# An edge histogram taken out of the attention turns and put beside the row gather

## The edit

The histogram is counted by node number with 47 high and 64 low digits instead of by owner and tile, in the gather stage and between the experts. Two blocks of 16 columns share a PSUM sum of 94 by 128, of which the two diagonal blocks are added by two matmuls at the end; the counts go through memory to the node layout. The two-level key lists keep 24 of each 128 columns, and then 32 of each 512, 512 in all. The owner rounds are cut in halves and begin one turn sooner. The experts have two PSUM banks for outputs instead of four, the target scores stand between batches of experts, and the clamped scores come after the last batch's differences.

```diff
-PART, KEEP = 128, 48
+PART, KEEP = 128, 24
 NPART = JG // PART
-KEPT = NPART * KEEP
+WIDE, MORE = 512, 32
+NWIDE = JG // WIDE
+KEPT = NPART * KEEP + NWIDE * MORE
 HOTS = KEPT // 16
+LO, HI = 64, 47
...
-            body(B - 3, 1, (N_SIX - N_TURN) // 2, 0, 2, "hist")
-            body(B - 2, 0, N_SIX // 2, 0, 1, "owner6")
-            body(B - 1, 1, N_SEVEN // 2, N_SEVEN % 2, 0, "owner7")
+            body(B - 3, 1, (N_SIX - N_TURN) // 2, 0, 2, True)
+            body(B - 2, 0, N_SIX // 2, 0, 1, True)
+            body(B - 1, 1, N_SEVEN // 2, N_SEVEN % 2, 0, True)
...
+            sp.wait_ge(counts_ready, 1)
+            sp.dma_start(count_rows.rearrange("(h l) a -> h (l a)", h=HI), counts[:, :]).then_inc(counts_out, 16)
+            sp.wait_ge(counts_out, 16)
+            sp.dma_start(node_counts[:, :], count_rows[0:M, :].rearrange("(t p) a -> t (p a)", p=P)).then_inc(counts_in, 16)
...
-                        if ahead and extra == "hist":
-
-                            pe.wait_ge(hot_ready, b * H + k + 1)
-                            for j in range(16):
-                                q = 32 * (j % 4)
-                                pe.matmul(ps[q:q + 32, 2, 384:384 + P], hot_tile[:, k % 2, :, j], hot_own[:, k % 2, 0:P, j],
-                                          start=(j < 4), stop=(j >= 12))
-                        elif extra == "owner6" and k == 0:
-                            pe.matmul(ps[0:P, 2, 384:384 + NT], clampT[:, 0:P], fold[:, :], start=True, stop=True)
...
+            def histogram(i, slot, first=False, last=False):
+
+                pe.wait_ge(hot_ready, i + 1)
+                for j in range(0, 16, 2):
+                    mm = pe.matmul(ps[0:2 * HI, 7, 0:2 * LO], hot_hi[:, slot, j:j + 2, :].rearrange("p j n -> p (j n)"),
+                                   hot_lo[:, slot, j:j + 2, :].rearrange("p j n -> p (j n)"),
+                                   start=(first and j == 0), stop=(last and j == 14))
+                mm.then_inc(hist_done, 1)
...
-                    mm = pe.matmul(ps[0:P, 4 + e, k * D:(k + 1) * D], hid[:, e, k * P:(k + 1) * P], w2s[:, e, :],
+                    mm = pe.matmul(ps[0:P, 4 + e % 2, k * D:(k + 1) * D], hid[:, e, k * P:(k + 1) * P], w2s[:, e, :],
...
+            early = HOTS - 1 - EARLY * EX
+            for i in range(early):
+                histogram(i, i % 2, first=(i == 0))
             with pe.Fori(0, B - 1) as b:
                 for e in range(EX):
                     pe.wait_ge(hid_ready, b * EX + e + 1)
                     hidden(b + 1, e)
                     outputs(b, e)
+                    histogram(b * EX + (early + e), (early + e) % 2)
+            histogram(HOTS - 1, (HOTS - 1) % 2, last=True)
+            pe.wait_ge(counts_sunk, 1)
+            for j in range(2):
+                mm = pe.matmul(ps[0:HI, 7, 256:256 + LO], eye[0:2 * HI, j * HI:(j + 1) * HI],
+                               clampT[0:2 * HI, j * LO:(j + 1) * LO], start=(j == 0), stop=(j == 1))
+            mm.then_inc(counts_folded, 1)
...
+            for r in range(MORE // 8):
+                at = NPART * KEEP + 8 * NWIDE * r
+                best = [kept[:, at + 8 * g:at + 8 * g + 8] for g in range(NWIDE)]
+                groups = [f_key[:, g * WIDE:(g + 1) * WIDE] for g in range(NWIDE)]
+                for g in range(NWIDE):
+                    did(v.max(best[g], groups[g]))
+                settle()
+                for g in range(NWIDE):
+                    did(v.match_replace(groups[g], best[g], groups[g], -1.0))
+                settle()
...
                 for q in range(OWN_PARTS):
                     did(v.max(best[q], quarters[q]))
                 settle()
+                yield
                 for q in range(OWN_PARTS):
                     did(v.match_replace(quarters[q], best[q], quarters[q], -1.0))
                 settle()
+                yield
...
-                        if extra == "hist":
-                            v.tensor_tensor(clampT[:, 0:P], ps[:, 2, 384:384 + P], clampT[:, 0:P], ALU.add).then_inc(hist_added, 1)
-                        elif extra == "owner6" and k == 0:
-                            did(v.tensor_copy(clamped[0:P, :], ps[0:P, 2, 384:384 + NT]))
                         maxima((b + 1) * H + k, k + 1 - 2 * (k % 2), 0)
-                        if extra == "hist":
-                            v.wait_ge(hist_added, b * H + k + 1)
                     elif kind in ("cut0", "cut1"):
                         cut_maxima(int(kind[3]), b + off)
                     elif kind == "extra":
-                        if extra == "hist":
-
-                            hot_block(b * H + k + 2, k % 2)
-                        else:
+                        if owners:
                             next(owner_work, None)
...
+            iota_ps = ps[:, 6, 128:128 + LO]
             did(v.tensor_copy(adst_ps, adst[0:P, :, :]))
+            did(v.tensor_copy(iota_ps, iota[:, 0:LO]))
...
+            def hot_group(i):
+
+                if i > 1:
+                    v.wait_ge(hist_done, i - 1)
+                js = slice(16 * i, 16 * i + 16)
+                v.tensor_tensor(hot_lo[:, i % 2, :, :], bc(lo_h[:, js], 2, [128, 16, LO]),
+                                bc(iota_ps[:, 0:LO], 1, [128, 16, LO]), ALU.is_equal)
+                v.tensor_tensor(hot_hi[:, i % 2, :, :], bc(hi_h[:, js], 2, [128, 16, HI]),
+                                bc(iota_ps[:, 0:HI], 1, [128, 16, HI]), ALU.is_equal).then_inc(hot_ready, 1)
...
-            for g in range(GH):
-                target_score(g)
-            v.sem_inc(y_copied, EX)
-            with v.Fori(0, EARLY) as b:
-                expert_outputs(b)
+            v.sem_inc(y_copied, 2)
+            early = HOTS - 1 - EARLY * EX
+            for i in range(early):
+                hot_group(i)
+            for b in range(EARLY):
+                for e in range(EX):
+                    expert_output(b, e)
+                    hot_group(early + b * EX + e)
+                if b % 2:
+                    target_score(b // 2)
+            hot_group(HOTS - 1)
+            target_score(GH - 1)
+            v.wait_ge(hist_done, HOTS)
+            v.tensor_copy(clampT[0:2 * HI, :], ps[0:2 * HI, 7, 0:2 * LO]).then_inc(counts_sunk, 1)
...
+            v.wait_ge(counts_turned, 1)
+            did(v.tensor_copy(clamped[0:P, :], ps[0:P, 7, 320:320 + NT]))
+            settle()
+            clamped_scores()
```

More of the change, by code:

```diff
@@ L84, in constants @@
     iota = np.broadcast_to(np.arange(512, dtype=np.float32), (128, 512))
-    fold = np.ascontiguousarray(np.tile(np.eye(32, dtype=np.float32), (4, 1))[:, :NT])
     scale = np.ones((128, 1), np.float32)
     scale[:64] = HD ** -0.5
-    hot = np.broadcast_to(np.arange(128, dtype=np.float32)[None, :, None], (128, 128, 16))
-    hot = np.ascontiguousarray(hot).astype(bf)
     lower = np.tril(np.ones((EX, EX), np.float32), -1)
     return {
-        "c_sel": sel.astype(bf), "c_ext": ext.astype(bf), "c_q_ones": q_ones, "c_fold": fold,
+        "c_sel": sel.astype(bf), "c_ext": ext.astype(bf), "c_q_ones": q_ones,
         "c_eye": eye, "c_eyeb": eye.astype(bf), "c_iota": np.ascontiguousarray(iota),
-        "c_scale": scale, "c_hot": hot,
+        "c_scale": scale,
         "c_part": RANKS * np.arange(128, dtype=np.float32)[:, None],
@@ L103, in graph_transformer_block @@
                             w_gat, att_vec, w1, b2, w2, gat_src, gat_dst,
-                            c_sel, c_ext, c_q_ones, c_fold, c_eye, c_eyeb, c_iota, c_scale, c_hot, c_part, c_lower,
+                            c_sel, c_ext, c_q_ones, c_eye, c_eyeb, c_iota, c_scale, c_part, c_lower,
                             out):
@@ L119, in graph_transformer_block @@
         upper_rows = nc.dram_tensor("upper_rows", (P * SPLIT, RES), F32, kind="Internal").ap()
+        count_rows = nc.dram_tensor("count_rows", (HI * LO, 1), F32, kind="Internal").ap()
         last_edges = nc.dram_tensor("last_edges", (L * 128, 1), F32, kind="Internal").ap()
@@ L143, in graph_transformer_block @@
         q_ones = sb("q_ones", [128, 1])
-        fold = sb("fold", [128, NT])
         eye = sb("eye", [128, 128])
@@ L148, in graph_transformer_block @@
         qk_scale = sb("qk_scale", [128, 1])
-        hot = sb("hot", [128, 128, 16], BF16)
         part = sb("part", [128, 1])
@@ L218, in graph_transformer_block @@
         kept = big[:, 7, 0:KEPT]
-        kept_i, low_i, code_i = (big[:, k, 0:KEPT].bitcast(I32) for k in (0, 1, 2))
+        kept_i, low_i, code_i, node_i = (big[:, k, 0:KEPT].bitcast(I32) for k in (0, 1, 2, 4))
         no_count, kept_real = big[:, 3, 0:KEPT], big[:, 5, 0:KEPT]
[L221 to L224, removed]
+        lo_h = sb("lo_h", [128, KEPT], BF16)
+        hi_h = sb("hi_h", [128, KEPT], BF16)
+        hot_lo = sb("hot_lo", [128, 2, 16, LO], BF16)
+        hot_hi = sb("hot_hi", [128, 2, 16, HI], BF16)
         lane_list = sb("lane_list", [128, CAP])
@@ L249, in graph_transformer_block @@
         clampT = sb("clampT", [128, 128])
```

(88 more changed lines are left out.)

## What the kernel has to compute

```python
h = h + attention(layernorm(h))                      # 8 batches, 8 heads
x = layernorm(h)
g = (x.reshape(M, D) @ W_gat).reshape(M, 4, 4)
e = leaky_relu(a_src[src] + a_dst[dst])              # 262144 edges + self loops
ee = exp(e - segment_max(e, dst)[dst])
agg = segment_sum(g[src] * ee / segment_sum(ee, dst)[dst], dst)
scores = layernorm(agg).mean(heads)                  # -> top 2 of 4 experts
out = sum(gate[e] * (gelu(x @ W1[e] + b1[e]) @ W2[e] + b2[e]) for e in range(4))
h = h + out
```

## Baseline

| what | before |
|---|---|
| time, median of 3 | 686.82 us (686.01 to 687.51) |
| profiled execution | 682.8 us, span 681.0 us |
| TensorE busy | 430.1 us (63%) |
| VectorE busy | 447.5 us (66%) |
| ScalarE busy | 266.1 us (39%) |
| GpSimd busy | 327.3 us (48%) |
| chain that ended last | POOL 26%, PE 26%, DVE 20%, issue 17%, ACT 5%, DMA 5% |

### Profiler output for the unedited kernel

How to read it: one execution, slowest core, us unless ns; L and a number is a source line. 1 busy time by engine, 2 the same in 40 slices (tenths; PEclk the granted TensorE clock), 3 DMA queues, 4 the chain that set the end, 5 groups by cost and what they waited for, 6 DMA issues and landing times.

```text
span 681.0 us, 8599 instructions
## 1 busy us (share of the span) xinstructions
PE 430.1 (63%) x2665; PEld 256.6 (38%) x2665; DVE 447.5 (66%) x1099; ACT 266.1 (39%) x536; POOL 327.3 (48%) x313
## 2 busy tenths in 40 slices
PE   2999999326677777777777754868099990003000
PEld 1565568213333434343434432336077770003000
DVE  8999993657386878787878799936911117205095
ACT  1977750043545454546464533445033220002022
POOL 2677777587778777400000000000577777775403
PEclk9999995555568798979897767655555555555555
DMA  7200000000000000100000000001101001481002
GB/s 258 59 1 1 0 1 2 12 1 0 2 2 2 3 3 2 32 0 0 0 0 2 2 1 1 1 0 12 9 9 8 8 9 7 81 37 30 8 0 46
DMA packets 20736, 11.11 MB, mean 16 GB/s; under 512 B 15951, under 2 KB 19371, under 8 KB 20445
## 3 DMA queue, kind: packets, MB, share of 16 engines
q0 software_dynamic: 9712, 1.91, 5.4%
q1 hardware_dynamic: 10653, 8.62, 4.5%
q10 hardware_dynamic: 336, 0.18, 0.1%
HBM read 6.67 MB, written 3.91 MB: 16 GB/s over the span
## 4 chain that ended last, share of the span: by engine, by line
POOL 26%; PE 26%; DVE 20%; issue 17%; ACT 5%; DMA 5%; POOLq 1%; DVEq 0%; ACTq 0%
POOL state L605 14%; POOL last_edges L554 10%; PE ps L801 6%; PE ps L809 6%; DVE negmax L1391 5%; PE ps L748 5%; PE ps L728 2%; POOL ends L612 2%; DMA node_rows<-tab 1%; DMA state<-node_rows,src_idx 1%; DVE hot_own L1204 1%; PE ps L716 1%; ACT big L992 1%; DVE clampT L1429 1%; DVE member L1080 1%
## 5 line engine op out<-in xcount | busy, mean ns | idle before, releaser
L605 POOL DMA_INDIRECT state<-node_rows,src_idx x96 | 94.4, 984 | 226.5 <-DMA node_rows<-tab 197.6
L594 POOL DMA_INDIRECT exchange<-lane_list,slot_i x104 | 114.3, 1099 | 32.5 <-issue 31.2
L554 POOL DMA_INDIRECT last_edges<-member x72 | 75.9, 1054 | 38.0 <-issue 21.6
L860 PE MATMUL ps<-w2s,tok_x 128*125 128x64 f32 x192 | 43.6, 402 | 72.4 <-ACT tok_x L1024 53.9
L1391 DVE TENSOR_REDUCE negmax<-ps 125x3 f32<-125x1125 f32 x64 | 84.3, 1323 | 5.0 <-PE ps L779 4.8
L860 PEld LDWEIGHTS ps<-w2s,tok_x 128*125 128x125 f32 x192 | 47.1, 332 | 89.4 <-ACT tok_x L1024 54.1
L801 PE MATMUL ps<-hot_own,hot_tile 128*32 128x125 bf16 x768 | 54.3, 414 | 27.7 <-DVE negmax L1391 24.4
L992 ACT ACTIVATE big<-ps 125x1125 f32<-125x1125 f32 x40 | 44.4, 1109 | 64.1 <-PE ps L809 64.0
L809 PE MATMUL ps<-big 64*125 64x375 bf16 x192 | 53.9, 396 | 19.7 <-DVE negmax L1391 15.2
L1204 DVE TENSOR_TENSOR hot_own<-own_h,hot 128x2000 bf16<-128x2000 bf16 x50 | 59.7, 1194 | 1.1 <-DVE h L1384 1.1
L898 ACT ACTIVATE state<-ps 64x375 f32<-64x375 f32 x112 | 53.6, 478 | 15.6 <-PE ps L670 14.0
(11 more groups left out here) (292 smaller groups left out, 878.9 us busy)
## 6 DMA issues: line engine op xcount, KB each, us to landing
exchange<-lane_list,slot_i POOLq DMA_INDIRECT x104
state<-node_rows,src_idx POOLq DMA_INDIRECT x96, 2.4
last_edges<-member POOLq DMA_INDIRECT x72, 2.1
big<-in_gat_dst SPq DMA_DIRECT2D x1, 1024.0 KB, 6.8
big<-in_gat_src SPq DMA_DIRECT2D x1, 1024.0 KB, 9.5
big<-maxT SPq DMA_DIRECT2D x64, 1.5 KB
upper_rows<-big SPq DMA_DIRECT2D x1, 843.8 KB
edge_rows<-big SPq DMA_DIRECT2D x1, 843.8 KB
```

The costliest lines, as they stand in the source:

```text
L554: pool.indirect_dma_start(out=last_edges, out_offset=bass.IndirectOffsetOnAxis(ap=tgt_slot_i[:, c:c + 1], axis=0), in_=tgt_val[:, c:c + 1] ...
L594: pool.indirect_dma_start(out=exchange, out_offset=bass.IndirectOffsetOnAxis(ap=slot_i[:, c:c + 1], axis=0), in_=lane_list[:, c:c + 1], in ...
L605: pool.indirect_dma_start(out=got[:, c, :], out_offset=None, in_=node_rows, in_offset=bass.IndirectOffsetOnAxis(ap=src_idx[:, c:c + 1], ax ...
L860: mm = pe.matmul(ps[0:P, 4 + e, k * D:(k + 1) * D], hid[:, e, k * P:(k + 1) * P], w2s[:, e, :], start=True, stop=True)
```

## Expected

It took the batch turns as bound by a loop of TensorE and VectorE, and the gather stage as paced by the gather. Gather 52 us earlier, less 9 us showing, saves 43 us: 644 us, range 625 to 664.

## Timing with the edit

Run time went up by 4.7%.

The changed kernel took 718.35 us (median; 716.14 to 721.73) where the kernel before took 686.41 us: ratio 1.0469, 95% interval 1.0437 to 1.0502. It is 32 us slower; I had forecast 644 us, 43 us faster. The profiled execution has a span of 714.3 us.

A forecast was written before the change was run, and what follows sets the result against it.

The forecast's parts named there:

- VectorE's work (about 107 us): Gather stage: 32 groups of compares 69 us, four target scores 22 us, outputs 10 us, about 107 us with the differences.
- TensorE's (2.5 us an expert step and 1.1 us of histogram): Gather stage: TensorE, full at 2.5 us an expert step, gains about 1.1 us of histogram in each of 28 steps.
- The forecast's way to a slower kernel: Gather stage and turns: slower gather issue, coupled experts and a lower clock give 703 us; chance of slower 0.06.
- a slower gather: Gather stage, slower case: dense compares slow the gather's issue, 96 issues at 1.45 us, costing 26 us.
- a clock at half in the turns: Attention turns, slower case: the granted clock falls to 0.5, so that only 25 us are saved.
- tightly coupled experts: Gather stage, slower case: the tight coupling of the experts adds 15 us.
- The hidden cost behind the gather: Gather stage: first edge sums begin some 30 us late, mostly hidden behind the gather; about 9 us shows before the end rows.
- The gain of the attention turns: Before the gather: 1.1 us net off each of 40 steps, 44 us, plus 8 us from sixth and seventh turns: 52 us.
- the one for the clock: Turn steps: 0.3 us of addition saved, set against less TensorE work and perhaps a lower granted clock, leaving 1.1 us net.
- The key lists: Beside the scatter into last_edges: these and the lane lists move nothing.

## Looking back

### Why the prediction was wrong

**The main cause: two engines in a circle.** The forecast added up, for the stage in which the node rows are gathered, VectorE's work (about 107 us) and TensorE's (2.5 us an expert step and 1.1 us of histogram), and took the larger, near 115 us, as if they ran side by side. That step failed: the edge sums began 185.5 us after the first gather. In the changed kernel VectorE copies an expert's output first and builds the one-hot group after it, and TensorE multiplies that group before it may go to the next hidden layer. Each engine works through its list in order. So a step is hidden layer and outputs, then copy, then compares, then histogram: 6.03 us in the trace, made of 3.6 us of TensorE and 2.3 us of VectorE, almost without overlap. Twenty-eight such steps are 169 us and outlast the gather, whose last issue was at 558 us while the first edge sums began at 624.8 us. The Trainium skill, page PSUM — Partial Sum Buffer, section Engine vs sequencer instructions, says that VectorE's queue is strict first in, first out, and that matmuls start in program order; the timeline agrees (copy at 452.32 us, compares at 452.59 and 453.72, histogram at 454.70, next hidden layer at 455.59).

**What shows it.** With the compares put before the copy (the reordered kernel), the same instructions in another order, the step was 3.36 us, the edge sums began 121.0 us after the first gather, near the 115 us forecast, and the kernel took 653.4 us, not 718.4: 65 us from two lines. That is 4.6% below the kernel before (ratio 0.954), 9 us from the forecast. With 30 of 32 histogram groups left out of the changed kernel the step was 2.52 us and the kernel took 652.5 us. By the traces, from the first gather to the end: 275.0 us changed, 210.7 us reordered, 204.0 us nearly without histogram, 200.5 us before. The circle is 64 us of the 74 us that the stage grew.

**Not the amount of work, not the banks, not the gather.** The compares cost what the forecast said: 1.21 us for 1024 elements and 0.93 us for 752, 2.1 us together beside 2.2. They all remain in the reordered kernel. With 30 of 32 groups left out, two output banks instead of four served a step of 2.52 us, the pace of the kernel before. Gathers were issued at the old pace during the compares: 96 in 118.7 us (122.5 us before), where the forecast had 113 us, since one issue came every 1.25 us and not every 1.18. The forecast's way to a slower kernel named a slower gather, a clock at half in the turns and "tightly coupled experts" for 15 us; the gather was not slower, the clock of the turns was near 0.79, and the coupling happened but was mis-sized by a factor of four, because the length of the circle was never added up.

**The hidden cost behind the gather was right.** The forecast let 9 us of the histogram show ahead of the end rows when the engines overlap. In the reordered kernel the stage is 10.2 us longer than before the change (210.7 for 200.5), and the edge sums start 28 us later in it (121.0 us after the first gather for 92.8), where the forecast had some 30.

**The gain of the attention turns was too large.** I took 1.1 us off each of 40 steps and 8 us off the later turns, so 52 us; the gather began 41 us sooner in the changed kernel. The five turns gave 31 us (139.8 for 170.6 us) where the sum had 44, and the rest 10 where it had 8. The five turns:

```profile
187.30:213.00 25.70, 19.17 (x145) 9.31 (x141) 13.10 (x17) 15.66 (x26) 19.61 (x21) 0.77 0.02 2
213.00:241.40 28.40, 21.55 (x158) 11.23 (x156) 13.91 (x20) 17.59 (x39) 21.70 (x23) 0.82 0.03 2
241.40:270.90 29.50, 22.71 (x159) 11.62 (x157) 13.85 (x20) 17.63 (x39) 21.97 (x23) 0.77 0.04 5
270.90:296.20 25.30, 18.43 (x158) 9.69 (x156) 13.92 (x20) 17.43 (x38) 1.35 (x1) 0.93 0.05 16
296.20:327.10 30.90, 25.08 (x159) 12.68 (x158) 13.85 (x20) 17.84 (x39) 0.00 (x0) 0.67 0.00 1
```

The last four rows are the same work. At a granted clock of 0.93 a turn takes 25.3 us, near the 25.4 us that the forecast implies (34.2 less eight times 1.1); at 0.67 it takes 30.9 us, and TensorE's busy time rises from 18.4 to 25.1 us. Before the change the turns had 0.90 to 0.95. The term that was mis-sized is the one for the clock: the sum allowed 0.3 us a step for it and for the rest, and with the mean clock near 0.79 the five turns were 28.0 us on average, 0.33 us a step longer than forecast. The shortfall itself varies: in the profile of the reordered kernel the gather began 46 us sooner than before the change, and in that of the kernel with 30 groups left out 31 us, with the same attention turns. Putting sixteen matmuls of constants into every turn step did not return the old clock (0.83, 30.8 us a turn), but they took only a third to a half of the time of the histogram's sixteen (0.40 to 0.61 us for 1.14), so whether less work on TensorE is the reason that the clock fell is not shown either way.

**The key lists lay off the path, as forecast.** In both traces the chain that ended last waits for the scatter into last_edges up to about 117 us.

### What to carry to other kernels

When work is put between two engines that hand results to each other, do not compare the two totals: walk once round the circle in the order of each engine's list and add it up. If engine A must finish X before B's Y, and B must finish Z, queued behind Y, before A's next X, a step is the sum and not the maximum. Queue what does not depend on the partner ahead of what does; here two exchanged lines were worth 65 us, more than the whole change moved.

### What the runs showed of the hardware that was not expected

The granted clock of TensorE changes from turn to turn, for the same instructions and in the same run, between 0.67 and 0.93, so one of its turns is 25.3 or 30.9 us long. The two levels are 1.2 and 2.4 GHz, and a stretch is a mix of them. Executions of the reordered kernel (compares before the copy) lie between 647.3 and 656.65 us, which agrees with it: in the profiles of two kernels with the same attention part, that part ended 14.6 us apart, at a clock of 0.83 and 0.71 between 187 and 327 us; 12.8 us of it lie in the five turns (134.9 and 147.7 us).

One gather issue of the reordered kernel lasted 6.33 us instead of 0.94. It lies over VectorE's subtractions and addition of 1,344 elements from SBUF to SBUF:

```profile
549.33 4.48 DVE L1550 TENSOR_TENSOR big<-big 125x1344 f32<-125x1344 f32 x3
549.77 6.33 POOL L616 DMA_INDIRECT state<-node_rows,src_idx  x1 [0.30 <-issue]
553.74 1.55 DVE L1551 TENSOR_TENSOR h<-h,big 125x1344 f32<-125x1344 f32 x1
```

The kernel with only two histogram groups shows one issue of 6.71 us over the same instructions, and the one with the matmuls of constants one of 6.34 us. The kernel before, with those at 563.6 us, shows none over 1.69 us beside them. The compares, which read one operand from PSUM, stretched none: in the changed kernel, where every gather ran beside them, the longest issue was 1.04 us. The Trainium skill, page SBUF — State Buffer, section SBUF: two separate sides, says that a VectorE operation with two SBUF inputs and a GpSimd operation that reads SBUF exclude each other on a shared pair of ports; the three long issues agree with that if an indirect gather's issue is such an operation, and the 1.69 us of the kernel before does not. No run here took the subtractions away, so the cause was not tried.
